# Ternary weights carried as bytes, two to a word, through four slots, with every Z-stage chunk turned by transfer

**Profile.** How to read it: one execution, slowest core, us unless ns; L and a number is a source line. 1 busy time by engine, 2 the same in 40 slices (tenths; PEclk the granted TensorE clock), 3 DMA queues, 4 the chain that set the end, 5 groups by cost and what they waited for, 6 DMA issues and landing times.

```text
span 684.6 us, 15606 instructions
## 1 busy us (share of the span) xinstructions
PE 639.8 (93%) x5169; PEld 374.8 (55%) x5169; DVE 470.0 (69%) x1031; ACT 374.7 (55%) x692; POOL 176.9 (26%) x205
## 2 busy tenths in 40 slices
PE   0789999999998999999988999999999999999995
PEld 0334444444444554455534477776776776767772
DVE  4878987677774555678878389878855555556553
ACT  1666646678786776677756224566543324233331
POOL 2233442222210000003324234000122534353422
PEclk9999999999999999999999999999999999999999
DMA  8999980997987877776675966996397777678641
GB/s 343 418 420 414 421 318 7 247 267 192 240 246 263 267 262 260 256 227 235 209 254 208 226 188 182 247 243 151 80 176 165 190 184 180 192 176 185 171 135 31
DMA packets 121887, 155.34 MB, mean 227 GB/s; under 512 B 79070, under 2 KB 79070, under 8 KB 117728
## 3 DMA queue, kind: packets, MB, share of 16 engines
q1 hardware_dynamic: 106064, 121.41, 60.2%
q0 software_dynamic: 6960, 20.99, 10.3%
q10 hardware_dynamic: 8800, 12.09, 6.0%
HBM read 119.57 MB, written 19.16 MB: 203 GB/s over the span
## 4 chain that ended last, share of the span: by engine, by line
PE 51%; issue 28%; DVE 7%; DMA 7%; POOL 3%; ACT 1%; another core or an unknown queue 1%; ACTq 0%; POOLq 0%; DVEq 0%; SPq 0%
PE bank L1602 18%; PE bank L1630 17%; DMA region<-in_adj_t 7%; PE bank L1478 5%; PE bank L1480 5%; PE bank L1479 5%; DVE region L1064 2%; DVE region L1060 1%; POOL rb L681 1%; ACT work L953 1%; POOL hb L688 1%; DVE work L1316 1%; DVE work L1084 1%; ACT work L960 0%
## 5 line engine op out<-in xcount | busy, mean ns | idle before, releaser
L1630 PE MATMUL bank<-region,work 128*128 (+1 forms) x624 | 141.3, 379 | 2.2 <-DVE work L1326 2.2
L953 ACT ACTIVATE work<-work 128x512 f32<-128x512 f32 x78 | 48.5, 622 | 148.4 <-DVE work L1316 143.9
L1478 PE MATMUL bank<-zreg,work 128*128 (+1 forms) x256 | 97.2, 380 | 6.4 <-DVE work L1247 4.6
L1602 PE MATMUL bank<-zreg,region 128*128 128x128 f16 x1728 | 101.1, 219 | 0.3 <-issue 0.3
L1602 PEld LDWEIGHTS bank<-zreg,region 128*128 (+1 forms) x1728 | 98.2, 98 | 5.0 <-issue 0.5
L1478 PE MATMUL bank<-region,work 128*128 128x512 f16 x192 | 74.5, 388 | 24.8 <-DVE region L1088 24.8
L1479 PE MATMUL bank<-zreg,work 128*128 (+1 forms) x256 | 97.0, 379 | 0.0
L1480 PE MATMUL bank<-zreg,work 128*128 (+1 forms) x256 | 97.0, 379 | 0.0
L1630 PEld LDWEIGHTS bank<-region,work 128*128 128x128 f16 x624 | 58.7, 98 | 68.2 <-issue 5.7
L825 ACT ACTIVATE junk<-work 128x512 f16<-128x512 f32 x116 | 72.8, 628 | 24.0 <-DMA work<-in_w 16.9
L1316 DVE TENSOR_TENSOR work<-bank,s 128x512 f32<-128x512 f32 x78 | 50.2, 685 | 44.8 <-PE bank L1602 27.6
(11 more groups left out here) (159 smaller groups left out, 930.9 us busy)
## 6 DMA issues: line engine op xcount, KB each, us to landing
work<-in_w SPq DMA_DIRECT2D x58, 512.0 KB, 4.4
region<-in_adj SPq DMA_DIRECT2D x16, 1024.0 KB, 10.6
region<-in_adj_t SPq DMA_DIRECT2D x16, 1024.0 KB, 7.7
work<-in_adj_t SPq DMA_DIRECT2D x32, 384.0 KB, 4.4
zreg<-s_scratch SPq DMA_DIRECT2D x24, 256.0 KB
xb<-in_w SPq DMA_DIRECT2D x10, 512.0 KB, 4.5
zreg<-in_x SPq DMA_DIRECT2D x4, 1024.0 KB, 9.8
h_scratch<-hb POOLq DMA_DIRECT2D x16, 256.0 KB, 3.4
```

What stands on the lines that cost most here:

```text
L953: nc.scalar.activation(h1[:, cols], pre[:, cols], ACT.Silu).then_inc(h1_ok, 1)
L1478: nc.tensor.matmul(dst, a_hi, b_hi, start=start, stop=False, skip_group_check=True)
L1602: last = nc.tensor.matmul(ps_h[b][f // 4][:, (f % 4) * P:(f % 4 + 1) * P], w, ht[n % RING][:, c:c + P], start=(f % 4 == 0 and d == 0 and h ...
L1630: last = nc.tensor.matmul(ps_y[b][:, :].rearrange("p (d c) -> p d c", d=DB), h1hl[:, b, h, f * P:(f + 1) * P], w, start=(f == 0 and h == 0 ...
```

**Starting point.**

| | before |
|---|---|
| median time | 686.09 us |
| profiled execution | 686.18 us |
| its span in the trace | 684.6 us |
| TensorE busy | 639.8 us (93%) |
| TensorE weight loads | 374.8 us |
| VectorE busy | 470.0 us (69%) |
| ScalarE busy | 374.7 us (55%) |
| GpSimd busy | 176.9 us (26%) |
| granted TensorE clock, mean | 0.996 |

**Reference program.**

```python
def adjacent_mat(adj):
    adj = adj + jnp.eye(adj.shape[0], dtype=adj.dtype)
    deg = jnp.sum(adj, axis=1)
    dinv = jnp.where(deg > 0, deg ** (-0.5), 0.0).astype(adj.dtype)
    return dinv[:, None] * adj * dinv[None, :]

def bit_quant(W):
    scale = jnp.clip(jnp.mean(jnp.abs(W), axis=-1, keepdims=True), 1e-05, None)
    return jnp.clip(jnp.round(W / scale), -1.0, 1.0) * scale      # forward value

# x: (2048, 512), adj: (2048, 2048); A = C = adj
x = x + (adj @ adjacent_mat((adj + adj.T) * 0.5)) @ layernorm(x)
h = layernorm(layernorm(x)) * gamma + beta
shared = silu(h @ bit_quant(sw1).T) @ bit_quant(sw2).T            # sw1: (1024, 512), sw2: (512, 1024)
probs = softmax(h @ router_w.T)                                   # 8 experts, the best one per token
eo[e] = silu(h @ bit_quant(ew1[e]).T) @ bit_quant(ew2[e]).T
x = x + shared + eo[argmax(probs)] * max(probs)
```

**Patch.** The integers become 8 bits wide. The values of a chunk's two halves of columns go as the two bytes of one 16-bit word, so a chunk is 512 words instead of 1024: four transposes on TensorE instead of eight, or a transposing transfer of 512 words, whose result lies in the second half of the destination. The Sign reads the bytes two apart and writes the two halves. The slots become four. All 28 chunks of the Z rounds are turned by transfers, with four semaphores in turn. VectorE writes bytes two apart. A short sequence at the start derives the constant -0.5 from a float32 to 8-bit conversion at its limits.

```diff
-        tern = work[:, 10240:12288].rearrange("p (b n) -> p b n", b=2)
-        steps16 = work[:, 10240:12288].bitcast(I16).rearrange("p (b n) -> p b n", b=2)
+        tern = work[:, 10240:12288].rearrange("p (b n) -> p b n", b=SLOTS_W)
+        words16 = work[:, 10240:12288].bitcast(I16).rearrange("p (b n) -> p b n", b=SLOTS_W)
+        steps8 = work[:, 10240:12288].bitcast(I8).rearrange("p (b n) -> p b n", b=SLOTS_W)
...
-        ALL_BY_DMA = 2 * EARLY
+        ALL_BY_DMA = EARLY_CHUNKS
...
-                sp.dma_start(dst.bitcast(I16).rearrange("p (k r) -> p k r", r=P), steps16[:, q % 2, :], transpose=True
-                             ).then_inc(turned[nth_by_dma(q) % 2], 16)
+                sp.dma_start(dst[:, WORDS:CHUNK].bitcast(I16).rearrange("p (k r) -> p k r", r=P),
+                             words16[:, q % SLOTS_W, :], transpose=True
+                             ).then_inc(turned[nth_by_dma(q) % 4], 16)
...
-                    if isinstance(m, int) and m == 0 and s < 2:
-                        turn(EARLY_CHUNKS - 3 + 2 * s)
+                    if isinstance(m, int) and m == 0 and s < 3:
+                        turn(EARLY_CHUNKS - 3 + s)
...
+                values = dst.rearrange("p (b w) -> p b w", b=2)
                 if by_dma(q):
                     act.wait_ge(*turned_by(q))
-                    nc.scalar.activation(dst, dst.bitcast(I16), ACT.Sign).then_inc(wt_ok, 1)
+                    nc.scalar.activation(values, dst[:, WORDS:CHUNK].bitcast(I8).rearrange("p (w b) -> p b w", b=2),
+                                         ACT.Sign).then_inc(wt_ok, 1)
                     return
                 act.wait_ge(tr_ok, turn_count(q))
-                nc.scalar.activation(dst, pst16[turn_bank(q, b)], ACT.Sign).then_inc(wt_ok, 1)
+                nc.scalar.activation(values, pst8[turn_bank(q, b)], ACT.Sign).then_inc(wt_ok, 1)
...
                 if not first:
-                    if by_dma(q - 2):
-                        dve.wait_ge(*turned_by(q - 2))
+                    before_q = q - (2 if is_late else SLOTS_W)
+                    if by_dma(before_q):
+                        dve.wait_ge(*turned_by(before_q))
...
-                    ins = nc.vector.tensor_scalar(words, rows, thr[:, b, 0, a:a + 1], None, ALU.mult)
+                    if kind == 1:
+                        bytes_, rows = steps.rearrange("p (k a c b) -> p a b k c", k=2, a=2, b=2)[:, a, :, :, :], \
+                            src[:, a * D:(a + 1) * D].rearrange("p (b k c) -> p b k c", b=2, k=2)
+                    else:
+                        bytes_, rows = steps.rearrange("p (w b) -> p b w", b=2), src.rearrange("p (b w) -> p b w", b=2)
+                    ins = nc.vector.tensor_scalar(bytes_, rows, thr[:, b, 0, a:a + 1], None, ALU.mult)
...
-                for k in range(8):
-
-                    dst = (k % 4) * 2 + k // 4 if kind == 1 else k
-                    last = nc.tensor.transpose(pst[bank_][:, dst * P:(dst + 1) * P], tern[:, b, k * P:(k + 1) * P], ident[:, :])
+                for k in range(4):
+                    last = nc.tensor.transpose(pst[bank_][:, k * P:(k + 1) * P], tern[:, slot, k * P:(k + 1) * P], ident[:, :])
```

More of the change, by code:

```diff
@@ L25 @@
 I16 = mybir.dt.int16
+I8 = mybir.dt.int8
 AX_X = mybir.AxisListType.X
@@ L62 @@
 BASE_W = D + 1
+SLOTS_W = 4
+WORDS = CHUNK // 2
 RING = 6
@@ L126, in build @@
         gb = sb("gb", [P, 2, D], F32)
-        late_words = gb[:, :, :].rearrange("p a d -> p (a d)").bitcast(I16).rearrange("p (b n) -> p b n", b=2)
+        late_words = gb[:, :, :].rearrange("p a d -> p (a d)").bitcast(I16).rearrange("p (b n) -> p b n", b=4)
+        late_steps = gb[:, :, :].rearrange("p a d -> p (a d)").bitcast(I8).rearrange("p (b n) -> p b n", b=4)
         xb = sb("xb", [P, 2, D], F32)
@@ L207, in build @@
         pst = [bank[6][:, :].bitcast(F16), bank[7][:, :].bitcast(F16)]
-        pst16 = [bank[6][:, :].bitcast(I16), bank[7][:, :].bitcast(I16)]
+        pst8 = [bank[i][:, :].bitcast(I8)[:, 0:CHUNK].rearrange("p (w b) -> p b w", b=2) for i in (6, 7)]
         ps_h = [[bank[4], bank[5]], [bank[0], bank[1]]]
@@ L224, in build @@
         const0 = sem("const0")
+        bound_seq = sem("bound_seq")
+        power_ok = sem("power_ok")
         tri_ok = sem("tri_ok")
@@ L261, in build @@
         tr_ok = sem("tr_ok")
-        turned = [sem("turned0"), sem("turned1")]
+        turned = [sem(f"turned{i}") for i in range(4)]
         wt_ok = sem("wt_ok")
@@ L367, in turned_by @@
                 d = nth_by_dma(q)
-                return turned[d % 2], 16 * (d // 2) + 16
+                return turned[d % 4], 16 * (d // 4) + 16
             return late_turned[q % 2], 16 * ((q - LATE_FROM) // 2) + 16
@@ L559, in turn_late @@
                 sp.wait_ge(tern_ok, q + 1)
-                sp.dma_start(dst.bitcast(I16).rearrange("p (k r) -> p k r", r=P), late_words[:, i % 2, :], transpose=True
+                sp.dma_start(dst[:, WORDS:CHUNK].bitcast(I16).rearrange("p (k r) -> p k r", r=P),
+                             late_words[:, i % 2, :], transpose=True
                              ).then_inc(late_turned[i % 2], 16)
@@ L613, in _ @@
             nc.gpsimd.memset(unit[:, 0:NT], 0).then_inc(consts, 1)
-            nc.gpsimd.memset(power[:, :], -0.5).then_inc(consts, 1)
+            pool.wait_ge(power_ok, 1)
+            nc.gpsimd.tensor_scalar(power[:, :], power[:, :], 0.5, None, ALU.mult).then_inc(consts, 1)
             nc.gpsimd.affine_select(out=before[:, :, :], in_=before[:, :, :], compare_op=ALU.is_gt, fill=0.0, base=0,
@@ L1020, in chained @@
                 dve.wait_ge(s, value)
+            wide = junk[:, 0:4 * UNROLL].bitcast(F32)
+            limits = junk[:, 4 * UNROLL:5 * UNROLL].bitcast(I8)
+            nc.vector.memset(wide[:, 0:UNROLL], 1000.0).then_inc(bound_seq, 1)
+            nc.vector.memset(wide[:, UNROLL:2 * UNROLL], -1000.0).then_inc(bound_seq, 1)
+            dve.wait_ge(bound_seq, 2)
+            nc.vector.tensor_scalar(limits, wide, 1.0, None, ALU.mult).then_inc(bound_seq, 1)
+            dve.wait_ge(bound_seq, 3)
+            nc.vector.tensor_tensor(power[:, :], limits[:, 0:UNROLL], limits[:, UNROLL:2 * UNROLL],
+                                    ALU.add).then_inc(power_ok, 1)
             dve.wait_ge(consts, 7)
@@ L1140, in z_low, with ternary @@
                                                    op0=ALU.mult, op1=ALU.subtract).then_inc(zlo_ok, 1)
-            def ternary(chunk, b, src, first=False):
+            def ternary(chunk, b, src, first=False, step=None):
                 q, kind, c = chunk
@@ L1161, in ternary @@
                 dve.wait_ge(w_seq, base + n)
+                is_late = isinstance(q, int) and q >= LATE_FROM
                 if not first:
-                    if by_dma(q - 2):
-                        dve.wait_ge(*turned_by(q - 2))
-                    else:
-                        dve.wait_ge(tr_ok, turn_count(q - 2))
+                    before_q = q - (2 if is_late else SLOTS_W)
+                    if by_dma(before_q):
+                        dve.wait_ge(*turned_by(before_q))
+                    else:
+                        dve.wait_ge(tr_ok, turn_count(before_q))
+                slot = q % SLOTS_W if step is None else step
+                steps = late_steps[:, b, :] if is_late else steps8[:, slot, :]
                 for a in range(k):
[L1169 to L1174, removed]
-                    ins = nc.vector.tensor_scalar(words, rows, thr[:, b, 0, a:a + 1], None, ALU.mult)
+                    if kind == 1:
[4 more added lines that the diff above has]
+                    ins = nc.vector.tensor_scalar(bytes_, rows, thr[:, b, 0, a:a + 1], None, ALU.mult)
                 if kind == 1:
@@ L1190, in early_round @@
                         q = early(rnd, s)[0]
-                        ternary(early(rnd, s), q % 2, raw_early[q % 3], q < 2)
+                        ternary(early(rnd, s), q % 2, raw_early[q % 3], q < SLOTS_W)
             part_low(0)
@@ L1260, in macro @@
                     if not weight_free(m):
-                        ternary(later(g, m - (g == 2), s), b, raw[:, b, :])
+                        ternary(later(g, m - (g == 2), s), b, raw[:, b, :], step=s)
                     if norm_t is not None and s in NORM_STEPS[g]:
@@ L1494, in _, with turn_w @@
             pe.wait_ge(consts, 7)
-            def turn_w(chunk, b, first):
+            def turn_w(chunk, step):
                 q, kind, c = chunk
@@ L1499, in turn_w @@
                     return
-                bank_ = turn_bank(q, b)
+                bank_ = turn_bank(q, step % 2)
+                slot = q % SLOTS_W if isinstance(q, int) else step
                 pe.wait_ge(tern_ok, q + 1)
@@ L1540, in early_round @@
                             chunk = (2 * EARLY + (EARLY + EARLY_W1) * (rnd - 2) - 1, 2, None)
-                        turn_w(chunk, (k8 - 1) % 2, first and k8 <= 2)
+                        turn_w(chunk, k8 - 1)
             early_round(1, 0, True)
```

(8 more changed lines are left out.)

**Predicted.** TensorE was taken to set the pace in Z and Y, with ScalarE a close second at the end of Z. 686.1 - 1.5 (Z) - 7.5 (Y) = 677.1 us; predicted 677 us, range 670 to 685 us.

**Outcome.** The edit hardly moved the run time (-0.49%).

The change took the kernel from 685.65 us to 682.01 us (medians of 10 runs each); the ratio is 0.9951 with a 95% interval of 0.9932 to 0.9969. That is faster, by a gain well under the 9 us forecast.

What follows compares the result with a forecast made beforehand.

Steps and rivals of the forecast that it cites:

- 1.5 us of gain: Z stage: of at most 4.8 us for 64 removed TensorE transposes, 1.5 us counted, as ScalarE takes over in the last rounds.
- the transfers carry half the words each, which costs nothing on the path: Transposing transfers: 28 of 512 columns in place of 20 of 1024, said to add no time on the path.
- ScalarE as the next limit: Last two Z rounds: ScalarE needs 2.7 us a chunk against TensorE's 2.5 us without transposes, so ScalarE takes over.
- The 2.5 us for TensorE's 12 matmuls: Last two Z rounds: a chunk's 12 matmuls of 208 ns take TensorE 2.5 us without transposes.
- TensorE as the pace of Z: Z stage: TensorE, busy 10.0 of 10 us in most stretches, sets the pace; work between its matmuls costs time directly.
- The size of a transpose: Z and Y stages: a transpose occupies TensorE for 16.9 us / 224 = 75 ns, at most 15.7 us in all.
- the term of 7.5 us: Y stage: 7.5 us counted of at most 10.9 us for 144 removed transposes; ScalarE and VectorE have slack.
- The rival, bytes written at half the rate,: VectorE's writes two apart in Z and Y: half rate makes TensorE wait, near 692 us; slower by over 0.2% given 0.12.

**Why the prediction was wrong.**

Forecast was 677 us, a gain of 9; measured was 682.0, a gain of 3.6. The direction held and both stages missed. In the traces the gain up to the feed-forward stage is 1.65 us: 3.6 us of what is missing lie in Z, where 1.5 us of gain became 2.1 us of loss, and 3.8 us in Y, where 7.5 us became 3.7.

**The main cause, in Z.** More transfers made the chunks late. The prediction said that moving 8 more Z chunks to transposing transfers, at half the words each, costs nothing on the path, and counted 1.5 us of gain in Z. Z lost 2.1 us instead: the first step of Y behind the scale table (the table of the weights' scales, stored early in Y, behind the last Z chunk) came at 221.40 us, not 219.33. The weight chunks of Z run in a ring: a load into one of three buffers, ScalarE's sums, VectorE's integers, and then on one queue the transfer and the next load. With transfers for every chunk instead of every second one, the ring took 43.8 us for 15 chunks instead of 41.8. With 8 chunks turned by TensorE again and the bytes kept, the ring took 41.3 us, that step came at 218.92 us and the kernel took 680.0 us. With a fourth load buffer and all 28 by transfer, the ring took 40.8 us, the step came at 218.22 us and the kernel took 679.3 us. Issuing the load first with three buffers did not help (683.2 us): ScalarE then waited 8.0 us for transfers in place of 6.7 us, most of it for loads. So it is the load and transfer of a chunk waiting for one another in a ring that is one buffer short. In three traces with the change's own Z rounds the ring took 43.8 to 44.5 us, so both falls are clear of its spread. With the fourth buffer that step came 1.1 us earlier than before the change, not far from the 1.5 us counted.

**The step that failed there** is "the transfers carry half the words each, which costs nothing on the path". Half the words left the issue nearly as long (1.19 us against 1.23). They landed sooner with as many transfers as before, but not with 28: the median was 3.7 us for 20 transfers before, 2.8 us for 20 with half the words, and 3.7 us again for 28. So 8 more transfers were 8 more delays on the queue of the loads. The prediction looked at the total of words, not at the number of issues in a serial ring.

**ScalarE as the next limit** was half right. TensorE did run ahead and wait, 3.66 us at the start of Y, but ScalarE wasn't full: it waited 6.7 us from 157 to 199 us for loads and transfers. The 2.5 us for TensorE's 12 matmuls was a little short as well. In order of time one follows another every 215 ns, 2.6 us for 12; the count of 48 in 10 us takes in those that the window's ends cut.

**TensorE as the pace of Z** was mostly right. TensorE was busy for all of the 41.8 us that the ring took for 15 chunks before, and for 40.0 of 43.8 us after. In the kernel before, taking 42 of its Z transposes away moved the first step of Y behind the scale table 1.57 us forward.

**The size of a transpose** was too large: 75 ns was the union of busy time divided by the count. In the rest of Y's first group, where TensorE does set the pace, 48 fewer (those of 12 chunks; a 13th is turned just before a wait) saved 2.55 us, 53 ns each. With one transpose a chunk, 36 fewer again, it saved another 1.72 us, 48 ns each. So the whole Y stage could give 144 x 53 ns = 7.6 us, not 10.9.

**The step that failed in Y** is the term of 7.5 us; Y's slack was overrated. The prediction took 7.5 us for Y, nearly all that 53 ns each can give, and saw VectorE short of slack in the stretch with the normalization, but counted most of the gain there too. From the first step behind the scale table on, Y's three groups gave 2.55, 0.54 and 0.63 us, 3.7 in all. In the second group four steps with the normalization went from 17.6 to 17.4 us, and TensorE's waits for low halves from 0.2 to 2.7 us. With one transpose a chunk the kernel took 681.9 us, no less, and those waits were 4.2 us. So TensorE doesn't set the pace there, but the circle of ScalarE's high halves and sums and VectorE's integers, normalization and low halves does; which part of it, no run shows.

**The rival, bytes written at half the rate,** didn't come: 786 ns for 1024 against 821.

**What stays open.** The two traces differ by 1.65 us up to the feed-forward stage and the medians by 3.6. The difference lies within what single executions of the kernel before vary, and wasn't taken apart further. The totals of the two runs that mended the ring, 680.0 and 679.3 us, don't stand clear of the changed kernel's, which wasn't run again beside them; the times in their traces do.

**What to carry to other kernels.**

Work moved from the busiest engine to a transfer queue is paid in issues and landings, even when its bytes fall: count how many such steps stand in the ring that feeds the next stage, and give the ring one more buffer before giving it one more step. Price a small pipelined instruction by what a stretch at full pace gets shorter per instruction, not by busy time over count. When an engine at 100% loses work, look which ring is next in each stage, for its share of idle time in another stage says nothing of it.

**What the runs showed of the hardware.**

A transposing transfer of 512 words a partition cost nearly as much to issue as one of 1024, 1.19 against 1.23 us. It could land sooner, at best 2.4 us after its issue against 3.1; the median was 2.8 against 3.7 us for 20 transfers each, but 3.7 us again for 28 of the smaller. The Trainium skill, DMA: Bandwidth & Descriptors, section DMA Transpose (X-bar), Constraints, allows only 2-byte elements there, on what it calls the ucode-transpose path. The change keeps to it by packing two bytes to a word, and no run here tries another width.

In the changed kernel the granted clock fell to 0.50 (1.2 of 2.4 GHz) within TensorE's wait of 3.66 us at the start of Y and stayed there until about 208 us, so that some 5 us of matmuls ran at half speed. It cost nothing, as TensorE still came 1.65 us early to its next wait. With the first wait largely filled by unused matmuls the clock fell at the end of that next wait instead, and the rest of Y's first group took 1.6 us longer. A lower clock was only as dear as what waited for TensorE then.

In the second group of Y the two byte writes of a chunk took 2.60 us when GpSimd's subtraction ran, and 0.89 us elsewhere, the same as before the change (2.59 and 0.88). From the groups in order of time, after:

```profile
317.06 0.89 DVE L1199 TENSOR_SCALAR work<-work,thr 128x512 int8<-128x512 f32 x2
325.04 2.45 POOL L698 TENSOR_TENSOR hb<-xb,hb 128x512 f16<-128x512 f32 x2 [11.49 <-ACT hb L919]
325.19 2.60 DVE L1199 TENSOR_SCALAR work<-work,thr 128x512 int8<-128x512 f32 x2
```

The Trainium skill, SBUF — State Buffer, section "SBUF: two separate sides", says that VectorE, in its two-port modes or (against a GpSimd instruction that reads SBUF) with two SBUF inputs, and GpSimd share a port pair that one of them holds for a whole instruction while the other stands still. The rows agree: the two writes, 1.30 and 1.38 us long, each ended 0.29 us after one of GpSimd's two subtractions. It may be one reason for the missing slack in that group; no run here took it away.
